# A threshold search in 15 rounds of two bits instead of 30 of one, and unprojected keys

**Trace summary.** The page is one execution under the profiler, slowest core; times in us unless marked ns, Lnnn a source line. Parts: engine busy times, 40 slices in busy tenths (PEclk is TensorE's granted clock), DMA queues, the critical chain, the costliest instruction groups (busy, mean ns, idle before and its releaser), DMA issues. The chain is left out here.

```text
span 3688.6 us, 77992 instructions
## 1 busy us (share of the span) xinstructions
PE 3578.9 (97%) x31350; PEld 2035.6 (55%) x31350; DVE 3203.3 (87%) x4509; ACT 2642.1 (72%) x4958; POOL 366.7 (10%) x329
## 2 busy tenths in 40 slices
PE   7899999999999999999999999999997989999998
PEld 4587444444444444444444444444445668888887
DVE  7566899999999999999999999999966767766664
ACT  3455798989889889989898988988896432223332
POOL 0133100000000000000000000000002204303323
PEclk9899999999999999999999999999998999999999
DMA  6900321122031122113112203110022100132332
GB/s 186 227 24 18 108 33 18 10 23 30 4 30 26 7 23 21 18 10 36 18 10 23 30 3 30 27 7 7 4 48 67 35 2 33 51 105 56 83 86 39
DMA packets 297388, 149.13 MB, mean 40 GB/s; under 512 B 216097, under 2 KB 275559, under 8 KB 294480
## 3 DMA queue, kind: packets, MB, share of 16 engines
q1 hardware_dynamic: 284752, 133.61, 19.6%
q0 software_dynamic: 12288, 10.70, 1.7%
HBM read 86.44 MB, written 63.83 MB: 41 GB/s over the span
## 5 line engine op out<-in xcount | busy, mean ns | idle before, releaser
L1277 ACT ACTIVATE probs<-attention_scores_t_sums 128x512 f32<-128x512 f32 x4043 | 2116.2, 598 | 238.2 <-PE attention_scores_t_sums L1201 235.3
L1201 PE MATMUL attention_scores_t_sums<-q_operand,k_operand 50*128 50x512 f32 x2048 | 702.7, 443 | 8.1 <-ACTq L1293 6.2
L1190 PE MATMUL attention_scores_q_sums<-attention_k_operand,attention_q_operand 48*128 48x512 f32 x2048 | 699.4, 439 | 0.0
L1201 PE MATMUL attention_scores_t_sums<-attention_q_operand,attention_k_operand 50*128 50x512 f32 x1995 | 680.9, 442 | 0.0
L1190 PE MATMUL attention_scores_q_sums<-k_operand,q_operand 48*128 48x512 f32 x1952 | 669.6, 440 | 0.2
L1315 DVE TENSOR_REDUCE max_parts<-attention_scores_q_sums 128x1 f32<-128x512 f32 x1008 | 639.1, 670 | 1.1 <-PE attention_scores_q_sums L1190 1.1
L1315 DVE TENSOR_REDUCE attention_max_parts<-attention_scores_q_sums 128x1 f32<-128x512 f32 x992 | 629.0, 670 | 0.0
L1308 DVE TENSOR_REDUCE max_parts<-attention_scores_q_sums 128x2 f32<-128x1024 f32 x504 | 605.9, 1202 | 4.7 <-PE attention_scores_q_sums L1190 4.5
L1211 PE MATMUL attention_o_psum_sums<-probs,v_heads 128*32 128x256 f32 x8192 | 602.1, 388 | 0.0
L1211 PE MATMUL attention_o_psum_sums<-probs,attention_v_heads 128*32 128x256 f32 x8192 | 600.8, 388 | 0.7 <-ACT o_sides L1273 0.5
L1308 DVE TENSOR_REDUCE attention_max_parts<-attention_scores_q_sums 128x2 f32<-128x1024 f32 x496 | 597.0, 1204 | 0.4 <-PE attention_scores_q_sums L1190 0.4
(11 more groups left out here) (338 smaller groups left out, 4682.9 us busy)
## 6 DMA issues: line engine op xcount, KB each, us to landing
expert_rows<-attention_empty_rows SPq DMA_DIRECT2D x16, 516.0 KB, 5.8
v_scratch<-value_chunk SPq DMA_DIRECT2D x16, 512.0 KB, 5.2
w_whole<-in_L_ffn_ew SPq DMA_DIRECT2D x8, 1024.0 KB, 7.0
experts_w_whole<-in_L_ffn_ew SPq DMA_DIRECT2D x8, 1024.0 KB, 5.6
q_operand<-q_scratch SPq DMA_DIRECT2D x24, 256.0 KB, 4.6
k_operand<-k_scratch SPq DMA_DIRECT2D x24, 256.0 KB, 6.4
attention_q_operand<-q_scratch SPq DMA_DIRECT2D x24, 256.0 KB, 4.8
attention_k_operand<-k_scratch SPq DMA_DIRECT2D x24, 256.0 KB, 6.5
```

Of the source, the lines that this page charges most:

```text
L1190: nc.tensor.matmul(SA[:, (2 * h + j) * CH:(2 * h + j + 1) * CH], QOP[b][64 * h:64 * h + ROWS, qt * P:(qt + 1) * P], KOP[b][64 * h:64 * h + ...
L1201: nc.tensor.matmul(scores_bank(n), KOP[b][64 * h:64 * h + ROWS + 2, kt * P:(kt + 1) * P], QOP[b][64 * h:64 * h + ROWS + 2, c * CH:(c + 1) ...
L1277: nc.scalar.activation(PR[:, tile, :], scores_bank(n), ACT.Exp).then_inc(st_free, 1)
```

**Old kernel.**

| what | value |
|---|---|
| time, median of 3 runs | 3687.28 us (3685.42 to 3692.07) |
| profiled execution, its span | 3688.6 us |
| TensorE busy in the span | 3578.9 us (97%) |
| VectorE, ScalarE busy | 87%, 72% |
| busy from 50 to 100 us: TensorE, VectorE, ScalarE | 44.59, 41.15, 21.27 us |
| busy from 100 to 150 us: TensorE, VectorE, ScalarE | 34.24, 35.44, 20.45 us |
| granted TensorE clock, 50 to 100 and 100 to 150 us | 0.97, 0.80 |
| first operation of the select phase, of the phase after it | 41.49, 145.39 us |

**Task.**

```python
x, xn = L0_attn_x, _layernorm(L0_attn_x)
# attention
xd = (xn @ W_down).reshape(b, t, h, s)
keys    = einsum('bthk,hik->bthi', xd, tokeys) * s ** -0.25
queries = einsum('bthk,hik->bthi', xd, toqueries) * s ** -0.25
values  = einsum('bthk,hik->bthi', xd, tovalues)
attn = softmax(einsum('bqhs,bkhs->bhqk', queries, keys))
# experts (batch of 1)
scores = softmax(xn @ wg + bg)
mask   = one_hot(top_k(scores, 2)).sum(-2)
masked = scores * mask
route  = masked / (masked.sum(0, keepdims=True) + 1e-6)
_, seq_ids = top_k(transpose(route), S // 2)    # 2048 of 4096 tokens for each of 16 experts
...
```

**Modification.** The query blocks and key blocks of the head weights are multiplied with each other in the front (2 products), so that a query takes one projection and a key none: the key is the down-projected row itself, copied once more by ScalarE, its low part made by GpSimd. Query products fall from 32 to 16. The 30-bit search becomes 8 rounds of two bits on the high 16 bits of the value and 7 on the low 14. Each round has three candidates: VectorE counts two, ScalarE the third, by the sum of signs; one product sums all three, and VectorE adds up the digit. Three rounds go with each chunk instead of four, and three chunks are projected ahead of the search.

```diff
             turn(0)
-            for n in range(3 * KC):
-                pe.wait_ge(blk_ready, n + 2)
-                if n >= 2:
-                    pe.wait_ge(bd_copied, n - 1)
-                nc.tensor.transpose(GP[n % 2][:, 0:P], BLK[:, n, :], ident).then_inc(bd_ready, 1)
+            for m in range(KC):
+                pe.wait_ge(blk_ready, KC + m + 2)
+                nc.tensor.matmul(GP[m][:, 0:P], BLK[:, m, :], BLK[:, KC + m, :], start=True, stop=True).then_inc(bd_ready, 1)
+            for m in range(KC):
+                pe.wait_ge(blk_ready, 2 * KC + m + 2)
+                pe.wait_ge(bd_copied, m + 1)
+                nc.tensor.transpose(GP[m][:, 0:P], BLK[:, 2 * KC + m, :], ident).then_inc(bd_ready, 1)
...
+        def before_search(down, queries, values):
+
+            for n in range(EARLY):
+                for m in range(KC):
+                    down(n, m)
+                if n:
+                    for half in range(2):
+                        values(n - 1, half)
+                for m in range(KC):
+                    queries(n, m)
+
+        def in_step(i, down, queries, values):
+
+            n, turn = EARLY + i // 3, i % 3
+            if turn == 0:
+                for half in range(2):
+                    values(n - 1, half)
+                queries(n, 0)
+            else:
+                if n + 1 < NCH:
+                    down(n + 1, turn - 1)
+                if turn == 1:
+                    queries(n, 1)
+                if n + 1 == NCH:
+                    values(n, turn - 1)
...
-                sp.wait_ge(lo_done, 4 * (n + 1))
+                sp.wait_ge(ql_done, KC * (n + 1))
+                sp.wait_ge(pool_done, VALUES_FILLED + KC * (n + 1))
...
+            for n in range(NCH):
+                for m in range(KC):
+                    pool.wait_ge(xd_copied, 2 * (n * KC + m + 1))
+                    nc.gpsimd.tensor_tensor(LO[n % NBUF][:, 2 + m, :], XD[n % 2][:, m, :],
+                                            HI[n % NBUF][:, 2 + m, :].bitcast(F32), ALU.subtract).then_inc(pool_done, 1)
...
             def sum_counts(i):
                 pe.wait_ge(counted, i + 1)
-                nc.tensor.matmul(TOTALS[:, 0:1], GROUPS[:, 0:P], COUNT[:, 0:1], start=True, stop=True).then_inc(summed, 1)
-
-            for m in range(KC):
-                down(0, m)
-            query_key(0)
-            query_key(1)
-            for m in range(KC):
-                down(1, m)
-            query_key(2)
-            query_key(3)
-            for half in range(2):
-                values(0, half)
-            query_key(4)
-            query_key(5)
-            for m in range(KC):
-                down(2, m)
-            pe.wait_ge(table_ready, 2)
+                pe.wait_ge(signed, EXPS + i + 1)
+                nc.tensor.matmul(TOTALS[:, 0:3], GROUPS[:, 0:P], COUNT[:, :], start=True, stop=True).then_inc(summed, 1)
+
+            before_search(down, queries, values)
+            pe.wait_ge(table_ready, CANDIDATES)
             for j in range(TC):
                 mm = nc.tensor.transpose(TURN[:, j * P:(j + 1) * P], BYTOK[:, j, :], CST[:, IDENT:IDENT + P])
             mm.then_inc(summed, 1)
-            query_key(EARLY)
-            pe.wait_ge(groups_in, 16)
-            for i in range(BITS):
+            for m in range(KC):
+                down(EARLY, m)
+            pe.wait_ge(tables_in, 32)
+            for i in range(STEPS_ALL):
                 sum_counts(i)
-                if EARLY + 1 + i < NQK:
-                    query_key(EARLY + 1 + i)
-                after_sum(i, values, down)
-            pe.wait_ge(counted, BITS + 1)
+                in_step(i, down, queries, values)
...
+                nc.scalar.copy(HI[n % NBUF][:, 2 + m, :], XDP[m][:, :]).then_inc(xd_copied, 1)
+
+            def queries(n, m):
+                l = n * KC + m
+                act.wait_ge(q_ready, l + 1)
+                nc.scalar.mul(HI[n % NBUF][:, m, :], QP[l % 2][:, :], D ** -0.5).then_inc(qh_done, 1)
...
+            def signs(i):
+                act.wait_ge(table_ready, CANDIDATES + i + 1)
+                first = i in (0, STEPS_HIGH)
+                nc.scalar.activation(TURN[:, :], KEYH if i < STEPS_HIGH else KEYS, ACT.Sign,
+                                     bias=TABLE[:, i, 2:3] if first else CAND[:, 2:3], accum_out=COUNT[:, 2:3]).then_inc(signed, 1)
...
+            for i in range(STEPS_ALL):
+                signs(i)
+                in_step(i, down, queries, values)
+                if i in (11, 13, 14):
+                    weights((11, 13, 14).index(i))
+            weights(3)
...
             link(nc.vector.tensor_copy(BYEXP, TURN[:, :]))
-            for i in range(BITS):
-                nc.vector.tensor_scalar(GE, BYEXP, CAND[:, :].bitcast(F32), 0.0, ALU.is_ge, ALU.add, accum_out=COUNT[:, 0:1])\
-                    .then_inc(counted, 1)
-                if EARLY + i < NQK:
+            link(nc.vector.tensor_scalar(BITS.bitcast(I32), BYEXP.bitcast(I32), LOW_BITS, None, ALU.logical_shift_right))
+            nc.vector.tensor_copy(KEYH, BITS.bitcast(I32)).then_inc(table_ready, 1)
+            dve.wait_ge(tables_in, 32)
+            dve.wait_ge(table_ready, CANDIDATES + 1)
+            for i in range(STEPS_ALL):
+                start, end = i in (0, STEPS_HIGH), i in (STEPS_HIGH - 1, STEPS_ALL - 1)
+                key = KEYH if i < STEPS_HIGH else KEYS
+                candidates = TABLE[:, i, 0:2] if start else CAND[:, 0:2]
+                nc.vector.tensor_scalar(MASKS[0][:, :], key, candidates[:, 0:1], -CH / 2.0, ALU.is_ge, ALU.add, accum_out=COUNT[:, 0:1])
+                ins = nc.vector.tensor_scalar(GE, key, candidates[:, 1:2], -CH / 2.0, ALU.is_ge, ALU.add, accum_out=COUNT[:, 1:2])
+                ins.then_inc(counted, 1)
+                if i == 0:
+                    link(nc.vector.tensor_scalar(BITS.bitcast(I32), BYEXP.bitcast(I32), (1 << LOW_BITS) - 1, None,
+                                                 ALU.bitwise_and))
+                if i == 3:
+                    link(nc.vector.tensor_scalar(KEYL, BITS.bitcast(I32), 2.0 ** -(LOW_BITS + 1), None, ALU.mult))
+                if i == STEPS_HIGH:
+                    link(nc.vector.memset(CUR[:, :], 0.0))
+                if i % 3:
                     low()
+                if not start:
+                    link(nc.vector.scalar_tensor_tensor(CUR[:, :], TABLE[:, i - 1, 3:6], DIGIT[:, :], CUR[:, :],
+                                                        ALU.mult, ALU.add))
+                if not end:
+                    link(nc.vector.tensor_tensor(BASE[:, :], CUR[:, :], TABLE[:, i + 1, 0:3], ALU.add))
                 dve.wait_ge(summed, 1 + i + 1)
-                link(nc.vector.tensor_scalar(TAKE[:, :], TOTALS[:, 0:1], KEEP0 - 0.5, None, ALU.is_ge))
-                link(nc.vector.copy_predicated(CUR[:, :], TAKE[:, :], CAND[:, :]))
-                if i < BITS - 1:
-                    link(nc.vector.tensor_scalar(CAND[:, :], CUR[:, :], 1 << (BITS - 2 - i), None, ALU.bitwise_or))
-
-            threshold = CUR[:, :].bitcast(F32)
-            link(nc.vector.tensor_scalar(GE, BYEXP, threshold, None, ALU.is_equal))
-            link(nc.vector.tensor_scalar(MASKS[0][:, :], BYEXP, threshold, None, ALU.is_gt))
-            link(nc.vector.tensor_tensor_scan(ORDER, CST[:, ONES:ONES + 1].to_broadcast([P, CH]), GE, 0.0,
-                                              ALU.mult, ALU.add))
-            link(nc.vector.tensor_copy(COUNT[:, 1:2], ORDER[:, CH - 1:CH]))
-            nc.vector.tensor_reduce(COUNT[:, 0:1], MASKS[0][:, :], AX.X, ALU.add).then_inc(counted, 1)
-            dve.wait_ge(summed, 1 + BITS + 1)
+                link(nc.vector.tensor_scalar(TAKE[:, :], TOTALS[:, 0:3], -0.5, 0.0, ALU.is_ge, ALU.add,
+                                             accum_out=DIGIT[:, :]))
+                if end:
+                    link(nc.vector.scalar_tensor_tensor(CUR[:, :], TABLE[:, i, 3:6], DIGIT[:, :], CUR[:, :],
+                                                        ALU.mult, ALU.add))
+                    if i < STEPS_HIGH:
+                        nc.vector.scalar_tensor_tensor(KEYS, KEYH, CUR[:, 0:1], KEYL, ALU.subtract, ALU.add).then_inc(table_ready, 1)
+                else:
+                    nc.vector.scalar_tensor_tensor(CAND[:, :], TABLE[:, i, 3:6], DIGIT[:, :], BASE[:, :],
+                                                   ALU.mult, ALU.add).then_inc(table_ready, 1)
+                if i < STEPS_ALL - 1:
+                    dve.wait_ge(table_ready, CANDIDATES + i + 2)
+
+            threshold = CUR[:, 0:1]
+            link(nc.vector.tensor_scalar(MASKS[0][:, :], KEYS, threshold, 0.0, ALU.is_gt, ALU.add, accum_out=COUNT[:, 0:1]))
+            link(nc.vector.tensor_scalar(GE, KEYS, threshold, None, ALU.is_equal))
+            nc.vector.tensor_tensor_scan(ORDER, CST[:, ONES:ONES + 1].to_broadcast([P, CH]), GE, 0.0,
+                                         ALU.mult, ALU.add).then_inc(counted, 1)
```

(153 more changed lines are left out.)

**Predicted.** A serial loop through ScalarE's third count was to bound the search: 14 intervals about 65 us, first sum about 6 us later, phase end some 1 to 5 us later. Predicted 3692 us, range 3674 to 3710.

**Effect.** The edit hardly moved the run time (+0.39%).

| what | before | after |
|---|---|---|
| time, median of 4 runs each | 3688.75 us | 3701.76 us (3698.09 to 3710.18) |
| ratio, 95% interval | | 1.0039 (1.0027 to 1.005) |
| profiled execution's span | 3688.6 us | 3696.3 us |
| TensorE busy in the span | 3578.9 us (97%) | 3559.6 us (96%) |
| first sum of counts | 68.19 us | 80.19 us |

The kernel is 13.0 us slower. In the two profiles the next phase begins 11.84 us later: the first sum comes 12.00 us later, the search takes 66.49 instead of 69.22 us, and what follows it takes 2.57 us more. (The two spans differ by 7.7 us only: the phases behind, whose code is the same, took 4 us less in this one execution.)

What follows compares the result with a forecast made beforehand.

Steps and rivals of the forecast that it cites:

- the three kinds of round: Search rounds, sum to sum: 4.2 us with a projection alone, 4.8 with projection and query, 4.7 with values and query.
- The sign and the reading of its sum: ScalarE's third count in a search round: 0.8 us, estimated from the 0.60 us eviction plus reading its sum.
- The terms named for the shortest round: After the sum: projection 0.15 us later, its eviction 1.92 after that, two copies 1.2, sign 0.8; given as 4.2.
- The start of the search: First sum of counts: about 6 us later than 68.2, waiting for two projections and four copies put before it.
- The tail: After the last sum of the search: saves half a microsecond, but may wait for the last stores.
- the forecast's reserve: At the phase's end: the tail may wait for the last stores; no size given.
- The forecast's strongest way to slower: Search loop, TensorE busy some 60%: granted clock halves for part; a third of rounds 2.5 us longer give 3704 us.
- The mechanism: In the search, sum, products, eviction, sign and next sum become one serial loop; 14 intervals take about 65 us.
- "same": Whole kernel: outcome of no change in time, chance 0.45.
- the case that was given 0.38: Whole kernel: outcome slower than before, chance 0.38.
- The 3660 us named for a loop that is not serial: Whole kernel: 3660 us were the search's sum, products, eviction and sign not one serial loop.

**Why the forecast held, and where its sum was wrong.**

**Main cause.** The change makes the kernel 13.0 us slower because it puts one of the three counts of every round, the sum of signs, on ScalarE, behind the evictions of the round before. Those evictions wait for products that TensorE issues only after the sum of the round before, and the next sum waits for the count. So halving the rounds (30 to 15) nearly doubled each: 69.22 us of search became 66.49. The 2.73 us saved could not pay for a first sum that comes 12.00 us later and for 2.57 us more behind the last sum. With the count taken ahead of the evictions and, in a round, the query's product ahead of the others, every operation kept, the kernel took 3682.56 us instead of 3701.76, and a round 3.27 us on average instead of 4.75. With the queries ahead of the value products before the search too, it took 3676.37, which is 0.9967 (0.9954 to 0.9979) of the kernel before. The arithmetic of the change is a small gain; the order of the queues made it a loss.

**The length of a round was right.** Forecast were 4.7, 4.8 and 4.2 us for the three kinds of round (values and a query, a projection and a query, a projection alone), by adding up sum, product, eviction and sign along the loop. Measured: 4.58, 4.63 and 4.15, almost without scatter in the first 11 intervals; the last three, into which weight copies, other products or a lower clock come, took 5.08, 7.37 and 4.75. The sign and the reading of its sum, estimated at 0.8 us, took 0.82 from start to end (88.44 to 89.26). The terms named for the shortest round add up to 4.07, not 4.2; the trace has the step that is not named, 0.14 us from the read's end to the next sum (89.26 to 89.40). The trace has ScalarE work in the order of its queue: the candidate was ready at 85.68 and the sign ran at 88.44, right behind three evictions. The Trainium skill says the same: "TensorE: Matmul & The Clock Gate", in the table at its head (row on the engine queue depth), gives ScalarE's queue as strict first in, first out.

**The start of the search was mis-sized by half.** The forecast had the first sum of counts some 6 us later than before, for two projections and four copies in front of it. From the route table to the first sum it is 4.87 us more than before. Left out was that the table itself, the values that the search counts, would be late: 72.42 instead of 65.29 us, 7.13 more. The timeline of the changed kernel:

```profile
62.65 0.65 ACT L560 COPY value_chunk<-select_values_sums 128x256 f32<-128x256 f32 x2 [2.60 <-DMA v_scratch<-value_chunk]
...
64.46 0.65 ACT L560 COPY value_chunk<-select_values_sums 128x256 f32<-128x256 f32 x2 [1.17 <-DMA v_scratch<-value_chunk]
...
65.71 0.69 DVE L599 SCALAR_TENSOR_TENSOR select_low<-select_queries_sums,select_high 128x512 fp32r<-128x512 f32 x1 [4.40 <-ACT select_high L553]
...
71.40 1.02 DVE L626 TENSOR_TENSOR select_eq<-select_first,select_second 128x512 f32<-128x512 f32 x1
...
73.39 4.84 PE L494 MATMUL select_x_down_sums<-xn_t,w_down 128*128 128x512 f32 x8
...
80.19 0.36 PE L520 MATMUL select_totals_sums<-select_count,select_groups 128*128 128x3 f32 x2 [1.96 <-ACT select_turned_sums L567]
```

The 7.13 us split into a phase start 0.64 later; 4.40 in which VectorE waits for the eviction of a query; and 2.1 for three operations of VectorE that took 1.36, 1.34 and 1.45 us instead of 0.69, 0.68 and 0.68 while GpSimd made the low parts of the keys. The 4.40 come from a value chunk put ahead of the search: ScalarE stood 2.60 and 1.17 us until the stores of the first chunk had left its buffers. With the queries evicted first, VectorE waited 1.37 us there and the table was 4.51 us earlier (0.74 of it since the phase began earlier in that execution). The kernel took 3697.68 us, 4.1 less, a difference that is not clear of the scatter by itself. The 0.64 are within what the start varies by: 41.36 to 43.12 us over the six profiles.

**The tail was forecast with the wrong sign.** It was to save half a microsecond, or to wait for the last stores. From the last sum to the first product of the next phase it took 13.13 us instead of 10.56. Two things end the phase almost together, VectorE's last operations and the last value stores. The timeline of the changed kernel:

```profile
147.36 0.90 DVE L660 SCALAR_TENSOR_TENSOR select_threshold<-select_steps,select_digit,select_threshold 128x3 f32<-128x3 f32 x1
...
150.11 5.61 POOL L486 TENSOR_TENSOR ffn_w_low<-select_w_whole,ffn_w_high 128x1024 fp32r<-128x1024 f32 x2 [1.86 <-ACT ffn_w_high L572]
150.53 1.19 SPq L466 DMA_DIRECT2D v_scratch<-value_chunk  x2
...
152.13 1.39 DVE L677 SCALAR_TENSOR_TENSOR select_first<-select_first,select_need,select_route 128x512 f32<-128x512 f32 x1
153.55 2.71 DVE L678 TENSOR_TENSOR expert_mask_ones<-expert_mask_ones,select_first 128x512 f32<-128x512 f32 x1
156.30 0.43 DVE L679 TENSOR_SCALAR expert_mask_bias<-expert_mask_ones 128x512 f32<-128x512 f32 x1
157.23 0.34 SPq L738 DMA_DIRECT2D ffn_z<-in_constants  x1
```

VectorE first. The operations at 152.13 and 153.55 took 0.75 and 0.69 us in the kernel before, whose GpSimd had ended at 138.50, before them; the one at 147.36 was held too, 0.90 us instead of 0.21 to 0.22. The three make 3.34 us more; without them VectorE would have needed 0.77 less than before, so the half microsecond was there. With the orders mended and, besides, ScalarE's copies of the four expert weight pieces, which release GpSimd's subtractions, moved into earlier rounds, the first two took 0.75 and 0.69 again, so GpSimd is the cause of VectorE's late end.

The stores would have held the phase almost as long. Half of the last chunk's values are projected only behind the last sum, and the last value stores are issued from 150.53 us on, 3.85 behind that sum; in the kernel before they were issued from 134.02 on, ahead of the last sum at 137.41. In the three kernels with the sign first VectorE has ended 2 us or more before the next phase, and that phase begins 6.59 to 6.60 us after this issue; here it is 6.70. An estimate from these figures is that GpSimd cost the tail a few tenths of a microsecond and no more. So the forecast's reserve, a wait for the last stores, was right, and left out of its sum. It is also why the kernel with the weight copies moved was no faster than the one with the orders alone (3680.86 against 3676.37 us): there the stores ended the phase, and GpSimd slowed the rounds.

**The clock mattered little.** The forecast's strongest way to slower was a granted clock at half in a third of the rounds. In the profiled execution one interval of 14 shows it: 134.56 to 141.93, 7.37 us, where the other rounds of its kind took 4.58, so 2.8 us. From 134 to 141 us the granted clock is 0.52, close to the lower of its two levels (1.2 GHz), and the value products of the round take 3.76 us instead of 2.03; from 80 to 134 us it is 1.00 (2.4 GHz), with TensorE busy 59 to 63%. TensorE had stood idle 2.91 us before that round. It had stood idle as long before the same round of the kernel with the queries first ahead of the search, where the clock stayed at 1.00 and the round took 4.58; there another round of this kind took 6.22 (clock 0.72 from 90 to 96 us). So the same idle stretch was followed by a lower clock in one execution and not in the other. Ahead of the search, after 10.04 us in which TensorE waited for the route table, the clock is lower too (0.72 from 72 to 79 us), and the two projections take 4.84 us instead of the 3.60 that they take earlier: some 1.2 us of the 4.87, an estimate from this difference. The profiled execution (3698.09 us) is the fastest of the four timed; what the clock did in the others is not shown.

**The sum.** Later first sum 12.00, shorter search -2.73, longer tail 2.57: 11.84 us, where the forecast said 1 to 5. It passes on: the attention's first exponent comes 11.44 us later. The medians differ by 13.0. The mechanism held, and so did the range, 3674 to 3710 us; but 3692 was 10 us short of the 3701.76 measured, since the start was put at half of what it took and the tail had the wrong sign, and the range held because it was wide, 18 us to either side. Of the three outcomes "same" had the largest chance, 0.45. The change is small, 0.4%, but its interval lies above 1: it is slower, the case that was given 0.38. The 3660 us named for a loop that is not serial were not reached either: with both orders mended the search took 45.74 us, 23.48 less than before, but the first sum still came 5.70 us later within its phase and the tail, up to the first operation of the next phase, took 4.63 more, and the kernel took 3676.37 us.

**What to carry to other kernels.**

Before an operation is moved to an idle engine, look at what stands ahead of it in that engine's queue, and what those instructions wait for: if they wait for work that the loop's own result releases, the engine's idle time is the latency of a loop and not free room. Put the short operation that feeds the loop ahead of the evictions, and the product whose eviction others wait for ahead of the rest (here the two were tried together). Follow the work that must end before a loop starts along its own chain, stores and buffers included, and do not count only what the diff puts right in front of the loop. At the end of a phase, look at which stores still have to land before counting on VectorE's last operations.

**What the runs showed of the hardware.**

In these runs a subtraction on GpSimd held up some instructions of VectorE until it had ended, and left others alone. Beside GpSimd's subtractions (1.26 to 2.8 us each), operations of VectorE with two inputs in SBUF, where the kernel's tiles lie, waited: a 128x3 one took 2.06 and 2.27 us instead of 0.22 and 0.16, a 128x512 one 2.71 instead of 0.69. The counts, with one such input and a scalar, kept their 0.74, and the low part of a query, whose other input is in PSUM, where TensorE's products lie, its 0.68. The trace shows the wait as busy time of the blocked operation, not as idle time in front of it. The Trainium skill tells of this on "SBUF — State Buffer", section "SBUF: two separate sides": the port pair that the two engines share is held by one for a whole instruction while the other blocks, and VectorE needs it for two inputs in SBUF, against an operation of GpSimd that reads SBUF. The traces agree: the 0.90 us operation at 147.36 ends at 148.26, where GpSimd's operation of 145.90, 2.35 us long, ends at 148.25.
